# Neighbour mask as contraction rows, channel products on GpSimd, the join in steps, and block 2's values weighted in full precision

### Which function is being tuned?

```python
# block 1: softmax of the positions' Gram, pooled weights
mm1 = softmax(einsum('bci,bcj->bij', x, x)); mm2 = einsum('boi,bij->boj', w_conv @ x, mm1)
x = einsum('bcs,bsj->bcj', gap, mm2) + x
# block 2: attention over 1024 positions, 16-channel queries and keys, 128-channel values
attn = softmax(einsum('bci,bcj->bij', q, k), axis=-1)
x = gamma * einsum('bcj,bij->bci', v, attn) + x
# block 3: attention among the eight neighbours of a position, and among neighbouring channels
att = softmax(where(adj, einsum('bkn,bkm->bnm', af, sf), -9e15), axis=2)
catt = softmax(where(cadj, einsum('bcn,bdn->bcd', xf, xf), -9e15), axis=-1)   # cadj: |c - d| == 1
# both outputs are added, ELU, mixed with x by gama
# block 4: 2-D FFT of a 16-channel projection, gains by the peaks of an energy histogram, inverse FFT
x = x + einsum('cm,bmhw->bchw', w_out, ifft2(fft2(w_in @ x) * gain))
```

### What does the change do?

The exponential `e1` goes straight into one full-precision product per half tile with unsplit values (`v1`); `e1h`, `e1l`, `v1h`, `v1l` and `attL` go. Rings grow from 2 to 5 (`e1`) and 5 to 7 (`e0`). The neighbour mask becomes 29 further contraction rows of `qs` and `ks`, which a DMA fills once; a near step is then four products. The channel scores, of which only the two beside the diagonal count, come from GpSimd: products of neighbouring columns of `x2T` (`cprod`), summed over the eight tiles by halving (`csum`); TensorE sums them over partitions with two one-column products, and VectorE writes the two weights into a banded matrix. `join` becomes `joinc` (channel part), `joina` (tiles 0 to 3) and `joinb` (tiles 4 to 7). The lists of steps of all engines are reordered, and the filler products `warm` rise from 28 to 31.

```diff
+MASKS = 29
+KS4 = KS3 + MASKS
 WIN = P + 2 * W
 WPAD = 256
+NW = N + 2 * W
+NEG = -2.0 ** 53
...
 
-RING0 = 5
-STAGE = 2
-RING = 3
+RING0 = 7
+STAGE = 5
 GROUPS = ((0, 1, 2), (3,))
 
...
+                                  ks[z][0:KS3, W + h * HALF:W + (h + 1) * HALF], True, True)
                     end(step, last)
                 elif name in ("shift1", "shift2"):
                     wait(pe, "shf_pair", b, 0 if name == "shift1" else 1)
                     t = begin(step)
                     end(step, nc.tensor.transpose(t[0:2 * CH, 0:P], pair[z][:].rearrange("p k u -> p (k u)").bitcast(F32),
-                                                  ident[:]))
+                                                  ident))
                 elif name == "scoreT":
                     pe.wait_ge(s["shift_in"][z], 32 * (b // 2 * 2 + 1))
                     t = begin(step)
                     for h in range(2):
                         ho = slice(h * HALF, (h + 1) * HALF)
-                        last = mm(t[:, ho], ks[z][:, cols], qs[z][:, ho], True, True)
+                        last = mm(t[:, ho], ks[z][0:KS3, W + i * P:W + (i + 1) * P],
+                                  qs[z][0:KS3, W + h * HALF:W + (h + 1) * HALF], True, True)
                     end(step, last)
                 elif name == "attH":
-                    wait(pe, "e1h_ready", b, i)
+                    wait(pe, "e1_ready", b, i)
                     wait(pe, "v1_ready", b)
                     t = begin(step) if i == 0 else tile(step)
-                    for k, vv in enumerate((v1h[z], v1l[z])):
-                        for h in range(2):
-                            ho = slice(h * HALF, (h + 1) * HALF)
-                            mm(t[:, ho], vv[:, i, :], e1h[:, EH_AT[b, i], ho], i == 0 and k == 0, False)
-                elif name == "attL":
-                    wait(pe, "e1l_ready", b, i)
-                    t = tile(step)
                     for h in range(2):
                         ho = slice(h * HALF, (h + 1) * HALF)
-                        last = mm(t[:, ho], v1h[z][:, i, :], e1l[:, EH_AT[b, i], ho], False, i == CH - 1)
+                        last = mm(t[:, ho], v1[z][:, i, :], e1[:, E1_AT[b, i], ho], i == 0, i == CH - 1)
                         if h or i == CH - 1:
                             inc(last, "att_used", b)
...
                 elif name == "chan":
-                    wait(pe, "x2T_ready", b)
-                    pe.wait_ge(s["masks_ready"][0], 3)
-                    t = begin(step)
-                    for u in range(CH):
-                        mm(t[:, 0:P], x2T[z][:, u, :], x2T[z][:, u, :], u == 0, False)
-                    end(step, mm(t[:, 0:P], identb[:], chainb[:], False, True))
+                    wait(pe, "cgram_ready", b, 3)
+                    pe.wait_ge(const_in, 16 * 2)
+                    t = begin(step)
+                    mm(t[:, 0:2], ident, edge[:], True, False, True)
+                    mm(t[:, 0:1], cgram[:, 0:P], one[:], False, False, True)
+                    end(step, mm(t[:, 1:2], cgram[:, 1:P + 1], one[:], False, True, True))
                 elif name == "chanT":
                     wait(pe, "ecn_ready", b)
                     t = begin(step)
-                    end(step, nc.tensor.transpose(t[:, 0:P], ecn[z][:], ident[:]))
+                    end(step, nc.tensor.transpose(t[:, 0:P], ecn[z][:], ident))
                 elif name in ("near", "nearT"):
                     if name == "near":
                         wait(pe, "dup_ready", b, 7)
                         wait(pe, "low_ready", b, 3)
-                        pe.wait_ge(s["masks_ready"][0], 3)
+                        pe.wait_ge(near_sem, 16 * 4)
+                        pe.wait_ge(s["ones_ready"][0], 15)
                         lhs, rhs = qs[z], ks[z]
                     else:
                         pe.wait_ge(s["shift_in"][z], 32 * (b // 2 * 2 + 2))
                         lhs, rhs = ks[z], qs[z]
                     t = begin(step)
                     for u in range(4 * i, 4 * i + 4):
-                        kind = 1 if u == 0 else 2 if u == CH - 1 else 0
-                        lo, hi = max(u * P - W, 0), min((u + 1) * P + W, N)
                         w0 = (u % 4) * WPAD
-                        off = w0 + lo - (u * P - W)
-                        first = u % 2 == 0
-                        mm(t[:, w0:w0 + WIN], identb[:], nearb[:, kind, :], first, False, True)
-                        last = mm(t[:, off:off + hi - lo], lhs[:, u * P:(u + 1) * P], rhs[:, lo:hi],
-                                  False, not first, True)
-                    end(step, last)
-                elif name == "join":
-                    if i == 0:
-                        wait(pe, "ecT_ready", b)
-                        wait(pe, "e2_ready", b, 1)
-                        begin(step)
+                        last = mm(t[:, w0:w0 + WIN], lhs[:, W + u * P:W + (u + 1) * P], rhs[:, u * P:u * P + WIN],
+                                  True, True)
+                    end(step, last)
+                elif name == "joinc":
+                    wait(pe, "ecT_ready", b)
+                    t = begin(step)
+                    for h in range(2):
+                        ho = slice(h * HALF, (h + 1) * HALF)
+                        last = mm(t[:, ho], ecT[z][:], x2[z][:, ho], True, False, True)
+                    inc(last, "join_chan", b)
+                elif name in ("joina", "joinb"):
+                    wait(pe, "e2_ready", b, int(name == "joinb"))
                     t = tile(step)
-                    mm(t[:, hc], ecT[z][:], x2[z][:, hc], True, False, True)
-                    for u in range(CH):
-                        lo = max(u * P - W, i * HALF)
-                        hi = min((u + 1) * P + W, (i + 1) * HALF)
-                        if lo < hi:
-                            off = lo - (u * P - W)
-                            last = mm(t[:, lo:hi], x2T[z][:, u, :], e2[z][:, u, off:off + hi - lo],
-                                      False, u * P + P + W >= (i + 1) * HALF and u in (4, 7), True)
-                    inc(last, "join_full", b)
+                    for u in range(4) if name == "joina" else ((4,), (4, 5, 6, 7))[i]:
+                        for h in range(2):
+                            if name == "joinb" and u == 4 and h != i:
+                                continue
+                            lo = max(u * P - W, h * HALF)
+                            hi = min((u + 1) * P + W, (h + 1) * HALF)
+                            if lo < hi:
+                                off = lo - (u * P - W)
+                                last = mm(t[:, lo:hi], x2T[z][:, u, :], e2[z][:, u, off:off + hi - lo],
+                                          False, (u, h) in ((4, 0), (7, 1)), True)
+                    if name == "joinb":
+                        inc(last, "join_full", b)
                 elif name == "xproj":
                     wait(pe, "x3_ready", b, 1)
-                    pe.wait_ge(const_in, 16 * 3)
...
-                    inc(go(ks[z][2 * G:3 * G, hc], t[k, 0:HALF], func), "khi_ready", b)
+                    inc(go(qs[z][0:G, wc], t[q, 0:HALF], func), "qhi_ready", b)
+                    inc(go(ks[z][2 * G:3 * G, wc], t[k, 0:HALF], func), "khi_ready", b)
                 elif name == "val1":
                     t = take(step)
-                    inc(go(v1h[z][:].rearrange("p u c -> p (u c)"), t[:, :], ACT.Copy), "v1h_ready", b)
...
                     t = take(step)
                     if E1_PRIOR[b, i]:
-                        wait(act, "e1l_ready", *E1_PRIOR[b, i])
+                        pb, pi = E1_PRIOR[b, i]
+                        wait(act, "att_used", pb, pi + (pi == CH - 1))
                     inc(go(e1[:, E1_AT[b, i], :], t[:, :], ACT.Exp), "e1_ready", b)
...
-                elif name == "val1":
-                    t = take(step)
-                    wait(dve, "v1h_ready", b)
-                    inc(vec.tensor_tensor(v1l[z][:].rearrange("p u c -> p (u c)"), t[:, :],
-                                          v1h[z][:].rearrange("p u c -> p (u c)").bitcast(F32), ALU.subtract),
-                        "v1_ready", b)
                 elif name == "score":
...
-                elif name == "e1l":
-                    wait(dve, "e1h_ready", b, i)
-                    inc(vec.tensor_tensor(e1l[:, EH_AT[b, i], :], e1[:, E1_AT[b, i], :],
-                                          e1h[:, EH_AT[b, i], :].bitcast(F32), ALU.subtract), "e1l_ready", b)
...
                 elif name == "chan":
                     t = take(step)
-                    inc(vec.tensor_reduce(nmaxc[z][:], t[:, 0:P], AX.X, ALU.max, negate=True), "nmaxc_ready", b)
+                    inc(vec.tensor_reduce(nmaxc[z][:], t[:, 0:2], AX.X, ALU.max, negate=True), "nmaxc_ready", b)
                 elif name == "ecn":
                     wait(dve, "ec_ready", b)
```

(186 more changed lines are left out.)

46 lines of the change are left out of this document (22 added, 24 removed), and 157 rows, old and new, of tables (ACT_STEPS, DVE_STEPS, PE_TEXT, POOL_STEPS).

### What does the profiler show before the change?

The page is one execution under the profiler, slowest core; times in us unless marked ns, Lnnn a source line. Parts: engine busy times, 40 slices in busy tenths (PEclk is TensorE's granted clock), DMA queues, the critical chain, the costliest instruction groups (busy, mean ns, idle before and its releaser), DMA issues.

```text
span 288.5 us, 4440 instructions
## 1 busy us (share of the span) xinstructions
PE 272.3 (94%) x1499; PEld 178.6 (62%) x1499; DVE 213.2 (74%) x325; ACT 186.2 (65%) x355; POOL 95.1 (33%) x102
## 2 busy tenths in 40 slices
PE   7999999999999899999999999799999799999994
PEld 3846555467677576747657464467867557765462
DVE  3865889789998786763489867799788775828383
ACT  0774676789997474766648776688748457674320
POOL 1045031505236878128004101354279814000000
PEclk9999999999999999999999999979999999999998
DMA  6951000000000000000000000000000000000015
GB/s 184 353 202 51 0 1 1 2 0 1 3 0 1 0 2 0 1 3 0 0 3 1 0 2 1 1 0 2 1 0 2 1 0 3 2 4 0 2 73 220
DMA packets 4520, 8.14 MB, mean 28 GB/s; under 512 B 1118, under 2 KB 2014, under 8 KB 4498
## 3 DMA queue, kind: packets, MB, share of 16 engines
q1 hardware_dynamic: 4498, 7.85, 7.8%
HBM read 5.68 MB, written 2.10 MB: 27 GB/s over the span
## 4 chain that ended last, share of the span: by engine, by line
PE 66%; DVE 10%; POOL 8%; ACT 8%; issue 3%; DMA 2%; SPq 1%; DVEq 0%; POOLq 0%; ACTq 0%
PE psum L360 64%; POOL e1h L1047 4%; ACT e L686 3%; DVE e1l L900 3%; DMA qs<-row 2%; ACT psum L677 2%; POOL ks L1040 1%; DVE nmax L884 1%; POOL qs L1037 1%; SPq L348 1%; DVE nmax L850 1%; ACT qs L669 1%; POOL regionb L1010 1%; ACT ks L670 1%; DVE x L860 1%
## 5 line engine op out<-in xcount | busy, mean ns | idle before, releaser
L1047 POOL CAST e1h<-e 128x1024 fp32r<-128x1024 f32 x32 | 42.6, 1333 | 34.7 <-ACT e L686 21.6
L900 DVE TENSOR_TENSOR e1l<-e,e1h 128x1024 fp32r<-128x1024 f32 x32 | 40.8, 1282 | 9.8 <-POOL e1h L1047 9.7
L686 ACT ACTIVATE e<-psum 128x1024 f32<-128x1024 f32 x32 | 32.8, 1025 | 20.6 <-DVE e1l L900 15.7
L850 DVE TENSOR_REDUCE nmax<-psum 128x1 f32<-128x1024 f32 x32 | 39.0, 1221 | 9.3 <-PE psum L360 8.7
L657 ACT ACTIVATE e<-psum,nmax 128x1024 f32<-128x1024 f32 x32 | 35.7, 1115 | 14.2 <-issue 9.6
L884 DVE TENSOR_REDUCE nmax<-psum 128x1 f32<-128x1024 f32 x32 | 38.0, 1217 | 3.9 <-PE psum L360 3.8
L677 ACT ACTIVATE psum<-psum,nmax 128x1024 f32<-128x1024 f32 x32 | 34.8, 1089 | 7.0 <-DVE nmax L884 6.3
L360 PE MATMUL psum<-e,v0n 128*64 128x512 f32 x128 | 31.0, 604 | 0.0
L360 PE MATMUL psum<-ks,qs 96*128 96x512 f32 (+2 forms) x96 | 30.1, 405 | 0.8 <-DVE ks L874 0.4
L360 PE MATMUL psum<-qs,ks 96*128 96x512 f32 (+2 forms) x96 | 28.9, 389 | 1.8 <-DMA qs<-row 1.3
L360 PE MATMUL psum<-xh 128*128 128x512 f32 x64 | 28.3, 442 | 0.6 <-DVE x L860 0.3
(11 more groups left out here) (175 smaller groups left out, 491.4 us busy)
## 6 DMA issues: line engine op xcount, KB each, us to landing
out<-xin SPq DMA_DIRECT2D x8, 256.0 KB, 2.1
xin<-in_x SPq DMA_DIRECT2D x3, 512.0 KB, 6.1
twist<-in_twist_in SPq DMA_DIRECT2D x1, 768.0 KB, 7.4
zz<-in_region_in SPq DMA_DIRECT2D x2, 360.0 KB, 3.5
xin<-in_x SPq DMA_DIRECT2D x2, 256.0 KB, 2.8
untwist<-in_untwist_in SPq DMA_DIRECT2D x1, 512.0 KB, 7.2
zz<-in_near_in SPq DMA_DIRECT2D x1, 288.0 KB, 4.4
rw<-in_rows_w SPq DMA_DIRECT2D x1, 256.0 KB, 2.7
```

Of the source, the lines that this page charges most:

```text
L686: inc(go(e1[:, E1_AT[b, i], :], t[:, :], ACT.Exp), "e1_ready", b)
L850: inc(vec.tensor_reduce(nmax0[z][:, i:i + 1], t[:, :], AX.X, ALU.max, negate=True), "nmax0_ready", b)
L900: inc(vec.tensor_tensor(e1l[:, EH_AT[b, i], :], e1[:, E1_AT[b, i], :], e1h[:, EH_AT[b, i], :].bitcast(F32), ALU.subtract), "e1l_ready", b)
L1047: done(gp.tensor_copy(e1h[:, EH_AT[b, i], :], e1[:, E1_AT[b, i], :]), "e1h_ready", b, i)
```

### How fast was the old version?

| What | Value |
|---|---|
| profiled execution, time / span | 290.33 us / 288.5 us |
| TensorE matmuls busy | 272.3 us (94%), 1499 records |
| VectorE busy | 213.2 us (74%) |
| ScalarE busy | 186.2 us (65%) |
| GpSimd busy | 95.1 us (33%) |
| GpSimd `e1h` casts, 32 | 42.6 us, 4% of the chain of waits |
| VectorE `e1l` differences, 32 | 40.8 us, 3% of the chain of waits |
| TensorE on the chain of waits | 66% |
| granted TensorE clock | 0.991 of full speed |

### What was expected?

TensorE was taken to bound the kernel where the change acts. From 290.5 us, 4 us more TensorE work and 8 us less waiting gave 286.5 us, between 277 and 296, with chance 0.57 of faster by over 0.2%.

### Did it help?

New time over old: 0.9635, so faster.

The changed kernel takes 279.96 us (median of four, 279.70 to 280.06); the kernel before took 290.54 us beside it. The ratio is 0.9635, with a 95% interval of 0.9619 to 0.9652: 10.6 us less. The profiled execution's span is 278.3 us, against 288.5.

A forecast was written before the change was run, and what follows sets the result against it.

The forecast's parts named there:

- TensorE bounds the attention stretches: In two blocks' second attention TensorE is busy 37.88 and 37.56 us of 40, so it waits little.
- the full-precision products cost 15 us: In attention, one full-precision product (0.93 to 0.97 us) replaces three fp32r (0.70 us), 64 times: about 15 us more TensorE work.
- mask and channel products give back 5 and 5.5 us: Mask off the near products saves 0.08 us, 64 times: 5 us; the channel Gram off TensorE, four times, saves 5.5 us.
- work grows by 4 us: TensorE's work over the whole kernel, products added less mask and channel Gram saved, grows by some 4 us.
- 8 us of waits go: Without GpSimd and VectorE between exponential and product, and with the join in steps, about 8 us of waits go.
- GpSimd's sums hide beside the neighbour path: GpSimd's sums for the channel scores lie beside the longer neighbour path and should hide; no size given.

The follow-up runs named there:

- e1: Not a run: the buffer of the exponential that the attention product reads; the change grows its ring from 2 to 5.
- e0: Not a run: a buffer whose ring the change grows from 5 to 7; the text does not say what it holds.

### Why the prediction had the direction and not the size

The main cause is that TensorE waits less, at about the same work. From start to start its work changes by an estimated +0.1 us: +10.6 for the full-precision products, -6.9 for the mask, -4.3 for the channel Gram, +0.7 for the fillers. The kernel became 10.6 us faster, so nearly all of it is waiting time that went. With the two splitting steps taken out of the kernel before, its ring of `e1` grown from two to five and its three fp32r products kept, 7.2 us went at the same TensorE work (283.5 us).

The forecast was 4.0 us less (286.5 us), as +4 us of work and -8 us of waits. The step that failed is the sum of TensorE's work, through its largest term: the full-precision products were put at 15 us more and take 10.6. So the work was mis-sized by 4 us and the waits by 2.6 us, both to the same side.

- **That TensorE bounds the attention stretches: right, and too much was made of it.** That it was busy for 38 of 40 us did not mean that little waiting was left, since a modelled end hides late starts. With the split taken out, at the same number of products, the time fell by 7.2 us, more than the 4.6 us of idle time that the two stretches of 40 us had shown; 4.1 us of it were gone from the busy time of the same 1499 matmul records (a part of that perhaps the clock).
- **That the full-precision products cost 15 us: mis-sized.** The price was taken from products of half-width weights running side by side, 0.93 to 0.97 us. One with full-width weights takes 0.86 us, so the term is 10.6 us. In the kernel before, with the split gone, the ring of `e1` grown to five and the order kept, the products made it 5.1 us slower (295.81 us): about half of the price came back at once as waits that went. With three fp32r products in their place the changed kernel took 273.29 us, 6.7 us less than with them.
- **That mask and channel products give back 5 and 5.5 us: right in sum by luck, each off.** They give back 6.9 and 4.3, so the two errors nearly cancel. The prediction took the work as time in any order. Put back into the changed kernel as idle products, these 11.3 us raised it to 290.47 us, by 10.5. Left out of the kernel before, they brought at most 4.4 us, because waits took much of their place.
- **That work grows by 4 us: wrong.** It grows by 0.1 us: 4.4 us of the difference are the full-precision term, 0.7 us more came back from mask and channel Gram, and 0.7 us went to three more fillers, which the sum had left out.
- **That 8 us of waits go: too little.** It is about 10.6. The prediction saw one main source, GpSimd and VectorE between exponential and product. With them went ScalarE's 15.7 us of waiting for VectorE to release `e1`, though ScalarE now waits about as long for TensorE's scores (18.9 us). A second part came from the reordered lists, which the sum had no term for: at about equal TensorE work, the changed kernel with the saved work put back takes 5.3 us less than the kernel before with only the full-precision products.
- **That GpSimd's sums hide beside the neighbour path: right, but only where the new order puts them.** With all of the change's arithmetic in the old order the kernel took 303.86 us; TensorE waited 4.88 us for one channel sum and 5.3 us for a GpSimd product that stood behind such sums, and the granted clock fell to 0.50 of full speed, the lower of its two levels of 1.2 and 2.4 GHz. In the changed kernel no wait of TensorE for those sums appears.

One chain of kernels leads from before to after: full-precision products in place of the split +5.1 us, then order, join in steps and rings -5.3 at about equal work, then less TensorE work in that order -10.5. The middle kernels fix the shares, and the total of -10.7 follows from the two ends; it is no check of its own. The first two shares are uncertain by some 2 us. How the 5.3 us divide among the order, the join in steps and the larger ring of `e0` was not separated.

The Trainium skill, "FP8 and Floating Point Precision", section "TensorE Precision Notes", says that a true FP32 product makes four passes through the array. If one pass takes as long as an fp32r product of this shape (0.23 us, measured), four would take an estimated 0.92 us; the trace has 0.86, which agrees roughly, and the measured figure is the one used above.

### What carries over to other kernels?

Price a changed product from start to start, in the shape and the width of weights that it will have, and not from a row that looks alike. Where one engine is busy in modelled lengths nearly all of the time, test how much it really waits by taking a dependence away at unchanged work. Judge a cheaper arithmetic together with the order of steps that it needs: here the same operations were 13.6 us slower with the steps merged into the old order and 10.6 us faster in the new one.

### What did the hardware show beyond the expected?

A full-precision product of 512 columns with 128 x 128 weights takes 0.86 us as two records, an fp32r one 0.23, so three fp32r products (0.70) are cheaper than the full-precision one. A pair of full-precision products with 64-column weights, side by side, takes 0.93 us (two pairs take 1.87 us from start to start, 122.38 to 124.25 in the kernel before), 8% more than one of full width. With the change in the old order, a wait of 4.88 us of TensorE came with a granted clock of 0.50, and the stretch of 5 us behind it, in which TensorE was busy 4.65 us, still had 0.54: that wait cost more than its own length.
